# Attention over edges: VectorE sums the product before it builds the one-hot of nodes, and sets six constants instead of GpSimd

## The chip, the cores and the metric

The kernel runs on one core of a Trainium2 chip. The metric is the device time of one execution in microseconds (us); lower is better. TensorE does the matmuls, VectorE (DVE) and ScalarE (ACT) the elementwise work, GpSimd (POOL) here mostly issues gathers, SyncE (SP) the other DMAs.

## The reference, cut to what matters

The program is a stack of four graph layers on 3125 nodes of 128 features and 103125 edges (src, dst), sorted by dst. The first three layers sum neighbours' features; the change is in the last one, which is an attention over edges:

```python
Q = (x @ Wq + bq).reshape(n, H, DH); K, V = ...           # H = 8 heads of DH = 16
score = jnp.sum(K[src] * Q[dst], axis=-1) / np.sqrt(DH)
score = jnp.exp(jnp.clip(score, -5.0, 5.0))
wV = jax.ops.segment_sum(V[src] * score[..., None], dst, num_segments=n)
z = jax.ops.segment_sum(score, dst, num_segments=n)
h = layer_norm(x + (wV / (z[..., None] + 0.001)).reshape(n, D), gamma1, beta1)
h = h + jax.nn.relu(layer_norm(h, gamma2, beta2) @ Wo + bo)
```

## The kernel before, in words

The program builds tables of the edges, runs seven dense passes over 25 tiles of nodes, and then the function `attention`, which takes the last 1070 us or so of the profiled execution. `attention` works in 202 steps (`s`) of 512 edges, four chunks of 128; six steps make a group (`g`, `j` is the step's place in it), and a group owns a window of 128 nodes. The steps run in a loop of twelve, with the first twelve and the last ones written out. Each engine has its own program and they meet at semaphores. One step is:

- POOL (L1479) issues four indirect DMAs, one for each chunk, that gather the rows K and V of 128 source nodes into `rows_kv`, which has room for six steps. The row numbers are an SBUF operand, a column of `first_index` for the first five steps and of `index` (`a_index`) later. A gather waits until the product three steps back is done (`prod_done`), so that POOL runs at most some three steps ahead.
- TensorE (L1574) spreads the queries to the edges, into the PSUM bank `q_bank`, two steps ahead.
- DVE has five instructions. L1699, the product: `q_bank` times the K half of `rows_kv`, into `prod`. L1702, the one-hot of nodes `pick`: it compares the edge's node number (`rel_cols`, `a_rel`) with `iota`, for L1590. L1705, the sum over each head's 16 products, into `score`. L1710, the message of the step before: the V half of `rows_kv` times the exponentials in `msg`. L1715, the clip of this step's scores.
- ACT (L1536) takes the exponential of the clipped scores, and builds the one-hots of queries (L1510, L1517) and the indices of later gathers (L1502).
- TensorE (L1590) multiplies the transposed `pick` with `msg` and adds up in `acc_bank`, two steps behind.

Between steps DVE, once a group, compares `iota` with a shift (L1634), divides by the sum of weights, and does two layer norms (L1641 to L1688). SP loads, once a group, row numbers and queries.

Nearly all SBUF tiles of `attention` (`rows_kv`, `pick`, `msg`, `prod` and others) are pieces of one buffer that an earlier stage used, and the trace calls all of them `counts`; lines tell them apart. `first_wide` is `a_first`.

At the start of `attention`, POOL makes `iota` (L1460, L1462) and six constants (L1463 to L1469), and then begins to gather. The order in each engine's program is written out by hand; no planner moves anything.

Of the kernel before, what the change touches and what calls it, by code (L numbers as in the profile page):

```python
# [17 lines left out]
I32 = mybir.dt.int32  # L18
ALU = mybir.AluOpType
ACT = mybir.ActivationFunctionType  # L20
AX = mybir.AxisListType
ENG = mybir.EngineType

P = 128
# [4 lines left out]
DH = D // H  # L29
# [44 lines left out]
EPS_LN = 1e-05  # L74
# [1200 lines left out]
def attention(nc, t, v, counts):  # L1275
# [13 lines left out]
    with ExitStack() as ctx:  # L1289
        room = Room(counts)  # L1290
        sb, ps, sem = phase(nc, ctx)
# [5 lines left out]
        prod = room.take("prod", [P, WIDE])  # L1297
        queries = room.take("queries", [P, 2, QN, D], BF16)
        shift = room.take("shift", [P, 2, P])
        total = room.take("total", [P, 2, TW])  # L1300
# [7 lines left out]
        score, clipped = sb("a_score", [P, 2, GC * H]), sb("a_clipped", [P, 2, GC * H])  # L1308
# [6 lines left out]
        iota = sb("a_iota", [P, P])  # L1315
# [11 lines left out]
        wide_ld, q_ld, h_ld, x_ld = ([sem(f"{n}{i}") for i in range(2)] for n in ("a_wide_ld", "a_q_ld", "a_h_ld", "a_x_ld"))  # L1327
        out_st = sem("a_out_st")
        gathered = [sem(f"a_gathered{i}") for i in range(RG)]
        consts, lane_ready = sem("a_consts"), sem("a_lane")  # L1330
        index_ready, spread_ready, shift_ready = sem("a_index"), sem("a_spread"), sem("a_shift")
        q_done, prod_done, sum_done, clip_done, exp_done = (sem(f"a_{n}") for n in ("q_done", "prod", "sum", "clip", "exp"))
# [124 lines left out]

        @block.gpsimd
        def _(pool):
            nc.gpsimd.iota(iota[:, :].bitcast(I32), [[1, P]], base=0, channel_multiplier=0).then_inc(consts, 1)  # L1460
            pool.wait_ge(consts, 1)
            nc.gpsimd.tensor_copy(iota[:, :], iota[:, :].bitcast(I32)).then_inc(consts, 1)  # L1462
            nc.gpsimd.memset(total[:, 1, :], 0.0).then_inc(consts, 1)  # L1463
            nc.gpsimd.memset(ones_row[:, :], 1.0).then_inc(consts, 1)
            nc.gpsimd.memset(eps[:, :], EPS_LN).then_inc(consts, 1)
            nc.gpsimd.memset(one[:, :], 1.0).then_inc(consts, 1)

            nc.gpsimd.memset(five[:, :], 5.0).then_inc(consts, 1)
            nc.gpsimd.memset(thousandth[:, :], 0.001).then_inc(consts, 1)  # L1469

            def step(s, g, j):
                if sub(s):
                    (s - (RG - 2)).count(pool, index_ready, held)
                    (s - (RG - 1)).count(pool, msg_done, held)
                    (s - (LEAD_OF_GATHERS - 1)).count(pool, prod_done, held)
                    preloaded = s.k is None and s.c < RG - 1
                    for c in range(GC):
                        column = v.first_index[:, s.c * GC + c:s.c * GC + c + 1] if preloaded else index[:, j, c:c + 1]
                        nc.gpsimd.indirect_dma_start(rows_kv[:, j, c, :], None, v.kv,  # L1479
                                                     bass.IndirectOffsetOnAxis(column, 0)).then_inc(gathered[j], 16)  # L1480

            turn, turns = over_steps(step)
            with pool.Fori(0, turns) as k:
                turn(k)
            tail(step)
            chain = Chain(pool, pool_steps)
            chain.step(nc.gpsimd.memset(inv_root[:, :], -0.5))
            for g in range(NG - 2, NG):
                for i, (var, ready) in enumerate(((var1, rstd1), (var2, rstd2))):
                    pool.wait_ge(var, g + 1)  # L1490
                    chain.step(nc.gpsimd.tensor_scalar(stat[:, i, LOG:LOG + 1], stat[:, i, MV.start + 1:MV.stop], EPS_LN, None, ALU.add))
                    nc.gpsimd.tensor_tensor(stat[:, i, RSTD:RSTD + 1], stat[:, i, LOG:LOG + 1], inv_root[:, :],
                                            ALU.pow).then_inc(ready, 1)
# [65 lines left out]

        @block.tensor  # L1560
        def _(pe):
            pe.wait_ge(consts, 5)
            pe.wait_ge(w_ld, 96)

            def spread(s, g, j):

                if sub(s):
                    (s + 1).count(pe, spread_ready)
                    if j == 0:
                        pe.wait_ge(q_ld[g.slot()], (g.c // 2 + 1) * 16 * QN * PARTS if g.k is None else  # L1570
                                   g.k * (16 * QN * PARTS) + (g.c // 2 + 1) * 16 * QN * PARTS)
                    (s - (QB - 1)).count(pe, prod_done)
                    for c in range(GC):
                        ins = nc.tensor.matmul(q_bank[s.slot(QB)][:, c * P:c * P + P],  # L1574
                                               node_of_edge[0:PARTS * QW, g.slot(), (j * GC + c) * P:(j * GC + c) * P + P],
                                               queries[0:PARTS * QW, g.slot(), j * QN // GS, :], start=True, stop=True)
                    ins.then_inc(q_done, 1)

            def step(s, g, j):
                spread(s + QUERIES_AHEAD, g + (j + QUERIES_AHEAD) // GS, (j + QUERIES_AHEAD) % GS)  # L1580
                s2 = s - 2
                if sub(s2):
                    ga = g if j >= 2 else g - 1
                    if j == 2:
                        (ga - 1).count(pe, total_ready)
                    (s2 + 1).count(pe, msg_done)
                    (s2 + 1).count(pe, pick_done)
                    (s2 + 1).count(pe, exp_done)
                    for c in range(GC):
                        ins = nc.tensor.matmul(acc_bank[ga.slot()][:, 0:TW], pick[:, s2.slot(MR), c, :], msg[:, s2.slot(MR), c, :],  # L1590
                                               start=j == 2 and c == 0, stop=False)
                    ins.then_inc(agg_done, 1)
                g1, g2 = g - 1, g - 2
                ending = g.k is None and g.c == NG
                if j == (0 if ending else 1) and group(g1):
                    (g1 + 1).count(pe, shift_ready)
                    g1.count(pe, total_ready)
                    nc.tensor.matmul(acc_bank[g1.slot()][:, 0:TW], shift[:, g1.slot(), :], total[:, (g1 - 1).slot(), :],
                                     start=False, stop=True).then_inc(acc_done, 1)
                if j == 0 and group(g2):  # L1600
                    (g2 + 1).count(pe, n2_ready)
                    g2.count(pe, n2T_ready)
                    nc.tensor.transpose(t_bank[:, 0:P], n2[:, :], v.ident[:, :]).then_inc(t_done, 1)
                if j == 1 and group(g2):
                    (g2 + 1).count(pe, n2T_ready)
                    g2.count(pe, res_ready)
                    nc.tensor.matmul(c_bank[:, 0:D], n2T[:, :], wo[:, :], start=True, stop=False)
                    nc.tensor.matmul(c_bank[:, 0:D], ones_row[:, :], bo[:, :], start=False, stop=True).then_inc(c_done, 1)

            for i in range(QUERIES_AHEAD):  # L1610
                spread(Num(i), Num(0), i)
            turn, turns = over_steps(step)
            with pe.Fori(0, turns) as k:
                turn(k)
            tail(step)

        @block.vector
        def _(dve):
            chain = Chain(dve, dve_steps)
            dve.wait_ge(cols_ld, 32)  # L1620
            dve.wait_ge(consts, 8)
            chain.step(nc.vector.tensor_copy(query_lane[:, :], v.lane[:, :]))
            for n in range(1, PARTS):
                chain.step(nc.vector.tensor_scalar(over[:, :], v.lane[:, :], float(n * QW), float(-QW), ALU.is_ge, ALU.mult))
# [68 lines left out]
            def step(s, g, j):  # L1693
                s1 = s - 1
                if sub(s):
                    turn = (s.c // RG + 1) * 16 * GC
                    dve.wait_ge(gathered[j], turn if s.k is None else s.k * (PAIR // RG * 16 * GC) + turn)
                    (s + 1).count(dve, q_done)
                    nc.vector.tensor_tensor(prod[:, :].rearrange("p (c d) -> p c d", c=GC), q_bank[s.slot(QB)][:, :].rearrange("p (c d) -> p c d", c=GC),  # L1699
                                            rows_kv[:, j, :, 0:D], ALU.mult).then_inc(prod_done, 1)  # L1700
                    (s - (MR - 1)).count(dve, agg_done)
                    nc.vector.tensor_tensor(pick[:, s.slot(MR), :, :], rel_cols[:, bass.ds(s.value(GC), GC)].unsqueeze(2).to_broadcast([P, GC, P]),  # L1702
                                            iota[:, :].unsqueeze(1).to_broadcast([P, GC, P]), ALU.is_equal).then_inc(pick_done, 1)
                    (s + 1).count(dve, prod_done)
                    nc.vector.tensor_reduce(score[:, s.slot(), :], prod[:, :].rearrange("p (n d) -> p n d", d=DH), AX.X,  # L1705
                                            ALU.add).then_inc(sum_done, 1)
                if sub(s1):
                    (s1 + 1).count(dve, exp_done)
                    wide = msg[:, s1.slot(MR), :, :]
# [498 lines left out]
```

## Time and profile before

| | us |
|---|---|
| median of 3 runs | 2214.62 (2214.53 to 2216.07) |
| the profiled execution, whole | 2211.75 |
| its span, first to last instruction | 2210.0 |
| busy: PE / DVE / ACT / POOL | 1544.4 / 1430.3 / 1073.4 / 1210.7 |
| POOL's gathers (L1479, 788 of the 808) busy | 782.5 |

The busy times are sums over stages with different limits: DVE's 65% of the span has a stage near 90% at the start, and 60 to 70% in `attention`. In the page's 40 slices POOL is at 7 tenths in every slice from the start of the gathers to the end, with 3 tenths idle in each.

### The profile page before, as it was taken

Reading aid. Unit: us, or ns where it says so; the run is one execution under the profiler, and the core shown is the slowest. Engines: PE = TensorE matmul, PEld = TensorE weight load, DVE = VectorE, ACT = ScalarE, POOL = GpSimd, SP = SyncE. Lnnn points to the kernel's source line nnn. Section 1 sums busy time; section 2 is a strip of 40 time slices with the busy share of each in tenths; the row PEclk is TensorE's granted clock in tenths of the full one; section 3 lists DMA queues with packets and bytes.
Section 4 is the critical chain, followed back from the end, with each engine's and each line's share of the span. In section 5 each row is a group of like instructions: output and inputs, shape, how many; then the busy total and the mean of one; then the engine's idle time right before and its main releaser. Section 6 shows DMA issues by size and latency. Waiting matters only on the chain. (4 is left out here: it accounts for less than half of the span.)

```text
span 2210.0 us, 42037 instructions
## 1 busy us (share of the span) xinstructions
PE 1544.4 (70%) x7805; PEld 1039.9 (47%) x7805; DVE 1430.3 (65%) x3765; ACT 1073.4 (49%) x2519; POOL 1210.7 (55%) x1484
## 2 busy tenths in 40 slices
PE   2777776899999999999945455554555545555554
PEld 1222223465555666666634444544444445444453
DVE  8999996545656633335655666666666666666665
ACT  6788885434553422222234555455545545555442
POOL 6544444323544411111147777777777777777774
PEclk8555557999999999999965555555555565555555
DMA  4000001101111111102354444444444444444442
GB/s 146 0 0 0 0 0 46 47 28 45 53 49 54 55 35 30 32 28 75 104 169 122 143 139 139 123 140 141 141 132 128 139 140 132 128 141 139 140 123 62
DMA packets 161687, 192.75 MB, mean 87 GB/s; under 512 B 42581, under 2 KB 129750, under 8 KB 161366
## 3 DMA queue, kind: packets, MB, share of 16 engines
q0 software_dynamic: 38784, 105.96, 16.3%
q1 hardware_dynamic: 122838, 86.10, 12.5%
q8 instruction: 20, 0.33, 0.1%
q14 instruction: 45, 0.37, 0.1%
HBM read 163.23 MB, written 25.04 MB: 85 GB/s over the span
## 5 line engine op out<-in xcount | busy, mean ns | idle before, releaser
L1479 POOL DMA_INDIRECT counts<-keys_values,a_index x788 | 782.5, 993 | 240.1 <-issue 194.7
L1590 PE MATMUL acc_bank<-counts 128*128 128x136 f32 x1616 | 422.5, 440 | 480.1 <-DVE counts L1710 456.0
L895 PE MATMUL z_bank<-y_parts,counts 128*128 128x384 bf16 (+1 forms) x3658 | 640.4, 327 | 1.2 <-DVE y_parts L1231 0.6
L1590 PEld LDWEIGHTS acc_bank<-counts 128*128 128x128 f32 x1616 | 360.6, 318 | 530.2 <-DVE counts L1710 500.1
L895 PEld LDWEIGHTS z_bank<-y_parts,counts 128*128 (+1 forms) x3658 | 357.8, 98 | 227.9 <-issue 4.1
L1699 DVE TENSOR_TENSOR counts<-aq_bank,counts 128x512 f32<-128x512 f32 x202 | 139.6, 691 | 343.3 <-DMA counts<-keys_values,a_index 256.2
L1536 ACT ACTIVATE counts<-a_clipped 128x32 f32<-128x32 f32 x202 | 46.3, 229 | 513.8 <-DVE a_clipped L1715 512.5
L428 POOL TENSOR_TENSOR key_low_build<-iota_b_build,src_cols_build 128x768 bf16<-128x768 bf16 x102 | 155.6, 1526 | 158.8 <-DVE flat_build L506 144.3
L1122 DVE TENSOR_REDUCE z_sum<-z_bank 128x128 f32<-128x384 f32 x150 | 83.6, 557 | 163.9 <-PE z_bank L895 159.6
L524 DVE TENSOR_TENSOR counts<-share_build,counts 128x300 f32 x408 | 166.7, 464 | 6.7 <-PE share_build L602 5.1
L602 PE MATMUL share_build<-flat_build,src_tile_build 128*128 128x300 bf16 x408 | 116.8, 443 | 71.6 <-ACT src_tile_build L568 42.8
L506 DVE TENSOR_TENSOR flat_build<-iota_wide_build,src_cols_build 128x2400 bf16<-128x2400 bf16 x102 | 152.1, 1491 | 1.6
L1510 ACT ACTIVATE a_apart<-counts,a_query_lane 128x512 bf16<-128x512 bf16 x204 | 144.2, 707 | 12.5 <-DMA counts<-group_rel_rows 12.5
L602 PE MATMUL share_build<-flat_build,left_build 128*128 128x300 bf16 x408 | 116.7, 442 | 39.7 <-ACT left_build L568 38.9
L1517 ACT ACTIVATE counts<-a_apart,a_one 128x512 bf16<-128x512 bf16 x204 | 144.2, 707 | 0.2
L1710 DVE TENSOR_TENSOR counts<-counts 128x512 f32<-128x512 f32 x202 | 137.8, 682 | 0.0
L1702 DVE TENSOR_TENSOR counts<-a_rel,a_iota 128x512 f32<-128x512 f32 x202 | 137.5, 681 | 0.0
L1705 DVE TENSOR_REDUCE a_score<-counts 128x32 f32<-128x512 f32 x202 | 136.8, 677 | 0.0
L1574 PE MATMUL aq_bank<-counts 126*128 126x128 bf16 x808 | 120.8, 302 | 20.1 <-DMA a_beta<-in_L_gnn_beta 20.1
L1004 ACT ACTIVATE hT<-t_bank 128x128 f32<-128x128 f32 x175 | 48.5, 277 | 168.4 <-PE t_bank L870 163.7
L884 PE MATMUL d_bank<-weights,hT 128*128 128x256 f32 x350 | 114.1, 408 | 18.2 <-ACT hT L1004 17.9
L561 ACT ACTIVATE key_low_build<-key_low_build 128x768 bf16<-128x768 bf16 x102 | 86.0, 843 | 69.4 <-POOL key_low_build L428 69.4
(180 smaller groups left out, 2111.4 us busy)
## 6 DMA issues: line engine op xcount, KB each, us to landing
counts<-group_rel_rows SPq DMA_DIRECT2D x34, 768.0 KB
counts<-keys_values,a_index POOLq DMA_INDIRECT x788
self_term<-s_out SPq DMA_DIRECT2D x150, 64.0 KB, 1.6
s_in<-self_term SPq DMA_DIRECT2D x150, 64.0 KB, 1.8
counts<-query_parts SPq DMA_DIRECT2D x306, 10.5 KB
residual<-x_in SPq DMA_DIRECT2D x75, 64.0 KB, 1.6
counts<-counts SPq DMA_DIRECT2D x2, 1792.0 KB, 11.7
x_in<-in_x SPq DMA_DIRECT2D x50, 64.0 KB, 1.8
```

The costliest lines, as they stand in the source:

```text
L428: nc.gpsimd.tensor_tensor(square[:, g.slot(), :, :].rearrange("p (h c) n -> p h c n", h=2)[:, :, 0:BY_POOL, :], place.unsqueeze(1).unsquee ...
L506: nc.vector.tensor_tensor(right[:, g.slot(), :, :, :], iota_wide[:, :, :].unsqueeze(1).to_broadcast([P, 2, KW, 4]), keys.unsqueeze(2).to_b ...
L524: nc.vector.tensor_tensor(window, share[GB * j + i][:, 0:KW].rearrange("p (t w) -> p t w", w=WP), window, ALU.add).then_inc(column_sums, 1)
L602: ins = nc.tensor.matmul(share[j * GB + i][:, 0:KW], left[j][:, i % 2 * GB + c, :], right[:, j, i % 2, :, c], start=c % 2 == 0, stop=c % 2 ...
L895: return nc.tensor.matmul(bank(p, dt)[:, 0:width], counts[:, bass.ds(dt.value(P) + source * NA, P)], y3[(p - 1) % 2][:, source, 0:width], ...
L1479: nc.gpsimd.indirect_dma_start(rows_kv[:, j, c, :], None, v.kv, bass.IndirectOffsetOnAxis(column, 0)).then_inc(gathered[j], 16)
L1510: return chain.start(nc.scalar.activation(apart[:, s.slot(), :], rel_wide[:, g.slot(), j * GC * P:(j + 1) * GC * P], ACT.Square, bias=quer ...
L1517: nc.scalar.activation(node_of_edge[:, g.slot(), j * GC * P:(j + 1) * GC * P], apart[:, s.slot(), :], ACT.Relu, bias=one[:, :], scale=-1.0 ...
L1590: ins = nc.tensor.matmul(acc_bank[ga.slot()][:, 0:TW], pick[:, s2.slot(MR), c, :], msg[:, s2.slot(MR), c, :], start=j == 2 and c == 0, sto ...
L1699: nc.vector.tensor_tensor(prod[:, :].rearrange("p (c d) -> p c d", c=GC), q_bank[s.slot(QB)][:, :].rearrange("p (c d) -> p c d", c=GC), ro ...
L1702: nc.vector.tensor_tensor(pick[:, s.slot(MR), :, :], rel_cols[:, bass.ds(s.value(GC), GC)].unsqueeze(2).to_broadcast([P, GC, P]), iota[:, ...
L1710: nc.vector.tensor_tensor(wide[:, :, 0:D].rearrange("p c (h d) -> p c h d", h=H), rows_kv[:, (j - 1) % RG, :, D:2 * D].rearrange("p c (h d ...
```

## The change

Two edits in `attention`. In a DVE step the sum over the heads moves from behind the one-hot of nodes to ahead of it. And the six constants are set by DVE at the start of its program instead of by POOL; `iota` stays with POOL and gets a semaphore of its own, for which DVE waits; TensorE waits for all six constants instead of five of POOL's eight counts.

```diff
-            nc.gpsimd.iota(iota[:, :].bitcast(I32), [[1, P]], base=0, channel_multiplier=0).then_inc(consts, 1)
-            pool.wait_ge(consts, 1)
-            nc.gpsimd.tensor_copy(iota[:, :], iota[:, :].bitcast(I32)).then_inc(consts, 1)
-            nc.gpsimd.memset(total[:, 1, :], 0.0).then_inc(consts, 1)
...
-            nc.gpsimd.memset(thousandth[:, :], 0.001).then_inc(consts, 1)
-
+            nc.gpsimd.iota(iota[:, :].bitcast(I32), [[1, P]], base=0, channel_multiplier=0).then_inc(iota_ready, 1)
+            pool.wait_ge(iota_ready, 1)
+            nc.gpsimd.tensor_copy(iota[:, :], iota[:, :].bitcast(I32)).then_inc(iota_ready, 1)
...
-            pe.wait_ge(consts, 5)
+            pe.wait_ge(consts, 6)
...
             chain = Chain(dve, dve_steps)
+            nc.vector.memset(total[:, 1, :], 0.0).then_inc(consts, 1)
...
+            nc.vector.memset(thousandth[:, :], 0.001).then_inc(consts, 1)
             dve.wait_ge(cols_ld, 32)
-            dve.wait_ge(consts, 8)
+            dve.wait_ge(consts, 6)
+            dve.wait_ge(iota_ready, 2)
...
                     nc.vector.tensor_tensor(prod[:, :].rearrange("p (c d) -> p c d", c=GC), q_bank[s.slot(QB)][:, :].rearrange("p (c d) -> p c d", c=GC),
                                             rows_kv[:, j, :, 0:D], ALU.mult).then_inc(prod_done, 1)
+                    (s + 1).count(dve, prod_done)
+                    nc.vector.tensor_reduce(score[:, s.slot(), :], prod[:, :].rearrange("p (n d) -> p n d", d=DH), AX.X,
+                                            ALU.add).then_inc(sum_done, 1)
                     (s - (MR - 1)).count(dve, agg_done)
                     nc.vector.tensor_tensor(pick[:, s.slot(MR), :, :], rel_cols[:, bass.ds(s.value(GC), GC)].unsqueeze(2).to_broadcast([P, GC, P]),
                                             iota[:, :].unsqueeze(1).to_broadcast([P, GC, P]), ALU.is_equal).then_inc(pick_done, 1)
-                    (s + 1).count(dve, prod_done)
-                    nc.vector.tensor_reduce(score[:, s.slot(), :], prod[:, :].rearrange("p (n d) -> p n d", d=DH), AX.X,
-                                            ALU.add).then_inc(sum_done, 1)
```

The first place is DVE's program in the loop of steps, before; `a_prod` is the semaphore `prod_done`:

```order
L1699 TENSOR_TENSOR counts<-aq_bank,counts 128x512 [waits a_q_done]
L102 REGISTER_ALU
L1702 ISA [waits a_agg]
L1702 TENSOR_TENSOR counts<-a_rel,a_iota 128x512
L1705 TENSOR_REDUCE a_score<-counts 128x32 [waits a_prod]
L102 REGISTER_ALU
L1710 TENSOR_TENSOR counts<-counts 128x4x128 [waits a_exp]
L1715 SCALAR_TENSOR_TENSOR a_clipped<-a_score,a_five 128x32 [waits a_sum]
```

The same place with the change, where lines are numbered one higher from L1700 on:

```order
L1700 TENSOR_TENSOR counts<-aq_bank,counts 128x512 [waits a_q_done]
L1703 TENSOR_REDUCE a_score<-counts 128x32 [waits a_prod]
L102 REGISTER_ALU
L1706 ISA [waits a_agg]
L1706 TENSOR_TENSOR counts<-a_rel,a_iota 128x512
L102 REGISTER_ALU
L1711 TENSOR_TENSOR counts<-counts 128x4x128 [waits a_exp]
L1716 SCALAR_TENSOR_TENSOR a_clipped<-a_score,a_five 128x32 [waits a_sum]
```

The sum (L1703) now stands directly behind the product that it waits for, and the one-hot of nodes (L1706) directly in front of the message (L1711).

## Rows read from the trace of the kernel before

**Rows 1.** Groups by line and form, 1160 to 2183: busy us, mean ns, idle before

```profile
L1479 POOL DMA_INDIRECT counts<-keys_values,a_index x788 | 782.5, 993 | 240.1 <-issue 194.7 <-DVE counts L1699 40.8 <-ACT a_index L1502 3.7
```

**Rows 2.** Line L1479, same stretch: ns min/median/max, first and last start us

```profile
L1479 POOL DMA_INDIRECT counts<-keys_values,a_index x788: 942/946/1454, 1160.6 to 2181.9; - x197
```

**Rows 3.** Waits, same stretch: us in total, times, longest us

```profile
DVE counts L1699 <- DMA counts<-keys_values,a_index: 253.1, 117, 4.1
...
POOL counts L1479 <- issue: 195.0, 640, 0.3
...
POOL counts L1479 <- DVE counts L1699: 40.8, 134, 0.3
```

**Rows 4.** Timeline from 1518.8, DVE and POOL: start us, us, what, [idle before]

```profile
1518.79 0.69 DVE L1699 TENSOR_TENSOR counts<-aq_bank,counts 128x512 f32<-128x512 f32 x1 [1.68 <-DMA counts<-keys_values,a_index]
1519.40 0.68 DVE L1702 TENSOR_TENSOR counts<-a_rel,a_iota 128x512 f32<-128x512 f32 x1
1519.68 1.22 POOL L1479 DMA_INDIRECT counts<-keys_values,a_index  x1 [0.30 <-DVE counts L1699]
1519.99 0.68 DVE L1705 TENSOR_REDUCE a_score<-counts 128x32 f32<-128x512 f32 x1
1520.59 0.68 DVE L1710 TENSOR_TENSOR counts<-counts 128x512 f32<-128x512 f32 x1
```

**Rows 5.** Timeline from 2035.1, DVE and POOL

```profile
2035.15 0.73 DVE L1702 TENSOR_TENSOR counts<-a_rel,a_iota 128x512 f32<-128x512 f32 x1
2035.15 0.94 POOL L1479 DMA_INDIRECT counts<-keys_values,a_index  x1 [0.30 <-issue]
...
2036.40 0.73 DVE L1710 TENSOR_TENSOR counts<-counts 128x512 f32<-128x512 f32 x1
2036.40 0.95 POOL L1479 DMA_INDIRECT counts<-keys_values,a_index  x1 [0.30 <-issue]
```

**Rows 6.** Timeline from 1672.1, DVE and POOL

```profile
1672.10 0.18 DVE L1715 SCALAR_TENSOR_TENSOR a_clipped<-a_score,a_five 128x32 f32<-128x32 f32 x1
1672.11 0.99 POOL L1479 DMA_INDIRECT counts<-keys_values,a_index  x1 [0.30 <-issue]
1672.20 0.28 DVE L1634 TENSOR_TENSOR counts<-a_iota,a_shift_col 128x128 f32<-128x128 f32 x1
```

**Rows 7.** Timeline from 1298.4, DVE and POOL

```profile
1298.46 1.20 POOL L1479 DMA_INDIRECT counts<-keys_values,a_index  x1 [0.30 <-issue]
1298.56 0.28 DVE L1634 TENSOR_TENSOR counts<-a_iota,a_shift_col 128x128 f32<-128x128 f32 x1
```

**Rows 8.** Timeline from 1509.7, DVE: an instruction that waits for the one before

```profile
1509.75 0.29 DVE L1671 TENSOR_TENSOR counts<-counts,a_beta 128x128 f32<-128x128 f32 x1
1510.08 0.30 DVE L1672 BATCH_NORM_STATS2 a_stat<-counts 128x6 f32<-128x128 f32 x1
```

**Rows 9.** Timeline from 1505.9, DVE's products and POOL's gathers of three steps

```profile
1505.94 0.69 DVE L1699 TENSOR_TENSOR counts<-aq_bank,counts 128x512 f32<-128x512 f32 x1 [3.08 <-DMA counts<-keys_values,a_index]
...
1507.18 0.94 POOL L1479 DMA_INDIRECT counts<-keys_values,a_index  x1 [0.30 <-issue]
...
1510.64 0.69 DVE L1699 TENSOR_TENSOR counts<-aq_bank,counts 128x512 f32<-128x512 f32 x1
...
1512.18 0.94 POOL L1479 DMA_INDIRECT counts<-keys_values,a_index  x1 [0.30 <-issue]
...
1514.32 0.69 DVE L1699 TENSOR_TENSOR counts<-aq_bank,counts 128x512 f32<-128x512 f32 x1 [0.25 <-issue]
...
1515.93 0.95 POOL L1479 DMA_INDIRECT counts<-keys_values,a_index  x1 [0.30 <-issue]
```

**Rows 10.** Timeline from 1134.1, the start of attention: POOL and DVE

```profile
1134.14 1.24 POOL L1479 DMA_INDIRECT counts<-keys_values,first_index  x1 [0.19 <-issue]
...
1149.08 0.69 DVE L1699 TENSOR_TENSOR counts<-aq_bank,counts 128x512 f32<-128x512 f32 x1 [9.26 <-PE aq_bank L1574]
...
1150.58 0.94 POOL L1479 DMA_INDIRECT counts<-keys_values,first_index  x1 [1.43 <-DVE counts L1699]
```

## What the rows say the change will do

> **What bounds the kernel now.** I read the groups by line of the attention stage first, because the page gives POOL one and the same share in every slice of it; then the waits of that stage, and then the timeline, to see what stands beside a long gather and a short one. In the groups POOL's gathers are busy for 782.5 us and idle ahead of them for 240.1 [rows 1], together 1022.6 us, which is the time from the first of these gathers to the end of the last (1160.6 to 2181.9 and one gather, [rows 2]). So POOL is never without a gather to do: the idle time is 0.3 us ahead of each of the 788, and no wait of POOL, for DVE included, was longer than that [rows 3]. DVE on the other hand waited 253.1 us for gathers to land [rows 3]. The stage ends when POOL has issued its last gather; a change here is worth what it does to POOL.
>
> The reader is to see next that a gather takes 946 ns in the middle case but 993 ns in the mean [rows 1, 2]. The 47 ns, times 788, are 37 us that some gathers take longer. [Rows 4] show where they come from. The gather at 1519.68 begins 0.89 us after the product (L1699), in the middle of the one-hot of nodes (L1702, from +0.61 to +1.29), and takes 1.22 us, 0.27 too long. The one-hot ends 0.40 after the gather began. In [rows 7] a comparison (L1634) ends 0.38 after a gather began, and it takes 1.20 instead of 0.95; in [rows 6] a clip (L1715) ends 0.17 after, and it takes 0.99. All three fit one line: the gather loses the time from its start to the end of the DVE instruction, less 0.13 us. The three DVE instructions read two tensors from SBUF. Gathers that begin while the sum runs (L1705, one input), as the three of [rows 9] do at +1.24, +1.54 and +1.61, take 0.94 to 0.95. POOL's waits name the product as releaser of 134 gathers [rows 3]: these begin some 0.9 after a product, as in [rows 4], and 134 x 0.27 = 36 us is nearly all of the 37.
>
> A rule of the Trainium skill bears on this (SBUF — State Buffer, Who interferes with whom): a DVE instruction with two SBUF inputs gets in the way of a GpSimd instruction that reads SBUF, and the one that starts first has the shared ports for its whole length. The first half agrees with the 1.22 us of [rows 4], a gather whose row numbers lie in SBUF. The second half does not hold the other way round: where gather and one-hot begin together, at 2035.15, DVE is held for 0.05 us [rows 5], not for the gather's 0.94.
>
> **Does the message hold gathers too?** L1710 also reads two SBUF tensors, but with the present order few gathers begin inside it: one that was held by the one-hot is followed by the next just behind the message. [Rows 5] stand in for that case. There two gathers in a row begin with a one-hot and with a message, and both DVE instructions take 0.73 instead of the 0.68 of [rows 4]. They give way alike, so I take it that they hold alike.
>
> **Part 1, the order of the step.** With the change the sum waits for the product directly. An instruction that waits for the one before it begins 0.33 after the start of one of 0.29 [rows 8], 0.04 behind its end; without such a wait DVE begins the next 0.60 after the last, 0.08 before its end [rows 4]. From the product's start: product 0 to 0.69, sum 0.73 to 1.41, one-hot 1.33 to 2.01, message 1.93 to 2.61. Before, the one-hot stood at 0.61 to 1.29 and the message at 1.80 to 2.48, with the sum between them.
>
> The 134 steps like [rows 4]: the gather at +0.89 now falls into the sum and is free, and the next follows 0.95 + 0.30 = 1.25 later, at +2.14, inside the message. It loses 2.61 - 0.13 - 2.14 = 0.34 instead of 0.27. The loss moves from one gather to the next and grows by 0.07: 134 x 0.07 = 9.4 us. The next product still follows the landing of its last gather, which moves along, so that this repeats.
>
> The other 63 of 197 steps lose next to nothing now (37 - 36). Three of them stand in [rows 9]. The gather at +1.24 begins before the one-hot, which gives way; the next one, at +2.49, would lose 2.61 - 0.13 - 2.49, below zero: nothing. The one at +1.54 falls into the one-hot: 2.01 - 0.13 - 1.54 = 0.34. The one at +1.61 loses 0.27. Mean 0.20, and 63 x 0.20 = 12.8 us. From both sides: none of them hit, 0; all hit at the worst point, 0.68 - 0.13 = 0.55 each, 35 us. I take the mean of the three that I can see. The group of six steps from 1505.94, of which the other three are like [rows 4], gives 3 x 0.07 + 0.61 = 0.82, times 33 groups 27 us; the two ways differ only in how common these steps are.
>
> On DVE itself a step gets 0.12 longer (0.04 of wait and 0.08 of lost overlap). That is 24 us over 202 steps, hidden by the 253.1 us in which it waits for gathers: POOL needs 5 us for a step's four gathers, DVE 2.6 for its five instructions, and a gather waits for a product three steps back. Were that cover gone, it would cost those 24 us. Only behind the last gather does 0.12 count, once or twice: 0.2 us. What is queued behind the waiting sum is the one-hot, message and clip, and behind the message TensorE's L1590, which has been waiting for it anyhow.
>
> **Part 2, the constants.** POOL's first gather, at 1134.14, comes earlier by less than a microsecond. It gains nothing: POOL runs twelve gathers ahead, and then waits 1.43 us for the first product, which waits for TensorE at 1149.08 after DVE was idle for 9.26 us [rows 10]. The six constants on DVE fit into that idle time. 0 us; at the most 1 us earlier if the start counted, and 0.1 later.
>
> **Sum.** 9.4 + 12.8 + 0.2 = 22.4 us. The profiled execution took 2211.75 and would take 2234.2; the median of the runs is 2.87 above it, so 2214.62 + 22.4 = 2237 us.
>
> **Rivals.**
> *The message holds no gather* (faster). Then the 134 steps lose nothing: -36, and the others lose 12.8 at the one-hot: -23 us, 2191 us. For it: no row shows a gather held by a message. Against it: [rows 5], where the message gives way exactly as the one-hot does. It decides the sign, since 36 us hang on it.
> *One-hot and message hold as one* (slower still). They now stand next to each other, and the message begins 0.08 before the one-hot ends. If a gather that waits for the one-hot is not let in between, it waits 0.60 longer: 0.94 and 0.87 instead of 0.34 and 0.27, mean 0.60, 63 x 0.60 = 38, with the 9.4 and 0.2 some +48 us, 2262 us. For it: in [rows 7] a gather was held to the end of an L1634 that began 0.10 after it. Against it: in [rows 6] the gather lost only 0.04, up to the clip's end, although L1634 had begun before that end.
> *The order does not matter to POOL* (no change). The long gathers would have another cause, the 37 us would stay, and DVE's 0.12 is hidden: 2215 us. The same page of the Trainium skill reports a probe in which such a two-tensor instruction did not stall a DMA issued by GpSimd, and infers that making descriptors needs only the write ports; by that rule this rival would hold. Against it: three lengths that fit one line, in [rows 4, 6, 7].
>
> **How the numbers follow.** The forecast gets 0.80, "the message holds no gather" 0.10, "hold as one" 0.05, "does not matter" 0.05. The forecast's own range is from none of the 63 steps hit (+9.6: 2224) to all of them at the worst (+44: 2259). A little is added below, since phases shift when gathers do, and the range goes up to "hold as one": 2220 to 2262. Left out are the two cases below, 0.15, and the ends. A measurement of this kernel can tell 0.2%, 4.4 us, from no change. Slower: 0.80 + 0.05 = 0.85; same 0.05; faster 0.10.
>
> **What would show it.** In the profile after: the mean gather goes from 993 to about 1020 ns (22 us over 788); products release no more long gathers, and the long ones begin during the message or the one-hot; each ends 0.82 (0.95 - 0.13) after the instruction that held it; POOL's idle time stays at 0.3 each. The sum begins 0.04 behind the product. I am wrong if gathers that begin inside a message take 0.95, or if POOL shows waits over 0.3 us in the middle of the stage, which would mean that DVE has become late.

## The result, and the profile after

The kernel with the change takes 2236.94 us (2236.57 to 2239.78, 4 runs), the kernel before 2214.57 us: a ratio of 1.0107, 95% interval 1.0092 to 1.0122. The profiled execution has a span of 2237.9 us.

The groups of the attention stage, 1164 to 2211 (busy us, mean ns, idle before), to be held against [rows 1]:

```profile
L1472 POOL DMA_INDIRECT counts<-keys_values,a_index x788 | 804.1, 1020 | 240.1 <-issue 193.5 <-DVE counts L1700 41.4 <-ACT a_index L1495 5.2
...
L1703 DVE TENSOR_REDUCE a_score<-counts 128x32 f32<-128x512 f32 x197 | 135.2, 686 | 6.7
```

and the gathers' line by itself, against [rows 2] (ns min/median/max, first and last start):

```profile
L1472 POOL DMA_INDIRECT counts<-keys_values,a_index x788: 942/946/1445, 1166.1 to 2208.8; - x197
```

and the waits of the same stretch, against [rows 3]:

```profile
DVE counts L1700 <- DMA counts<-keys_values,a_index: 247.4, 113, 4.7
POOL counts L1472 <- issue: 194.1, 637, 0.3
...
POOL counts L1472 <- DVE counts L1700: 41.4, 136, 0.3
```

POOL's idle time is the same to 0.1 us, 240.1, and none of it is longer than 0.3. Its gathers are busy for 804.1 instead of 782.5 us: 21.6 us, about all of what the median lost (22.4). The middle gather still takes 946 ns, so the loss is again in some that are held. DVE waits for gathers as before; the sum's 0.04 us of wait is the 6.7 us ahead of L1703, and it costs nothing.

A step of the common kind in the timeline, DVE and POOL, to be held against [rows 4]:

```profile
1501.34 0.69 DVE L1700 TENSOR_TENSOR counts<-aq_bank,counts 128x512 f32<-128x512 f32 x1 [2.43 <-DMA counts<-keys_values,a_index]
1502.06 0.69 DVE L1703 TENSOR_REDUCE a_score<-counts 128x32 f32<-128x512 f32 x1
1502.23 0.95 POOL L1472 DMA_INDIRECT counts<-keys_values,a_index  x1 [0.30 <-DVE counts L1700]
1502.66 0.68 DVE L1706 TENSOR_TENSOR counts<-a_rel,a_iota 128x512 f32<-128x512 f32 x1
1503.26 0.68 DVE L1711 TENSOR_TENSOR counts<-counts 128x512 f32<-128x512 f32 x1
1503.48 1.28 POOL L1472 DMA_INDIRECT counts<-keys_values,a_index  x1 [0.30 <-issue]
```

The gather at +0.89 falls into the sum and takes 0.95. The next begins at +2.14 in the message, which ends at 1503.94, 0.46 later: 0.46 - 0.13 = 0.33 too long, as measured. A step of the other kind, against [rows 9]:

```profile
1485.85 0.69 DVE L1700 TENSOR_TENSOR counts<-aq_bank,counts 128x512 f32<-128x512 f32 x1 [1.76 <-DMA counts<-keys_values,a_index]
...
1487.18 0.68 DVE L1706 TENSOR_TENSOR counts<-a_rel,a_iota 128x512 f32<-128x512 f32 x1
1487.23 1.45 POOL L1472 DMA_INDIRECT counts<-keys_values,a_index  x1 [0.30 <-issue]
...
1487.78 0.68 DVE L1711 TENSOR_TENSOR counts<-counts 128x512 f32<-128x512 f32 x1
```

This gather begins 0.05 after the one-hot, which ends 0.63 after the gather's start: 0.63 - 0.13 = 0.50, measured 0.50. The message had begun at 1487.78, before the one-hot's end, and did not hold it a second time.

Counted over all 788 gathers, the message holds 146 by more than 0.02 us, 45.6 us together, and the one-hot 42, 13.1 us. Before, the one-hot held 143, 36.4 us, and the message none. In both traces each gather so held ends 0.82 us after an instruction of DVE, as the prediction has it (0.95 - 0.13), to within 0.02.

At the start of attention, against [rows 10]:

```profile
1138.65 1.24 POOL L1472 DMA_INDIRECT counts<-keys_values,first_index  x1 [0.29 <-issue]
...
1153.64 0.69 DVE L1700 TENSOR_TENSOR counts<-aq_bank,counts 128x512 f32<-128x512 f32 x1 [8.23 <-PE aq_bank L1567]
...
1155.14 1.33 POOL L1472 DMA_INDIRECT counts<-keys_values,first_index  x1 [1.50 <-DVE counts L1700]
```

POOL still waits 1.50 us for the first product. All of this lies 4.5 us later than before, and so do the stages ahead of it from some 400 us on, which the change does not touch; therefore the spans of the two profiled executions differ by more than the medians. Of their 27.9 us, 4.5 lie there, 1.0 in the first twenty gathers (four of them are held, the one at 1155.14 for 0.39), 21.6 in the other 788, and 0.8 behind the last.

### The profile page after: what moved, and what is told of

Read it like the earlier page. It is cut to its first block and busy times, and to the rows that moved or that the text cites. A ratio compares the mean times of both kernels' runs of the same rounds, so it can differ in the third digit from the quotient of the medians.

```text
span 2237.9 us, 42037 instructions
## 1 busy us (share of the span) xinstructions
PE 1554.7 (69%) x7805; PEld 1046.4 (47%) x7805; DVE 1443.1 (64%) x3771; ACT 1073.5 (48%) x2519; POOL 1232.5 (55%) x1478
## 5 line engine op out<-in xcount | busy, mean ns | idle before, releaser
L1472 POOL DMA_INDIRECT counts<-keys_values,a_index x788 | 804.1, 1020 | 240.1 <-issue 193.5
L1700 DVE TENSOR_TENSOR counts<-aq_bank,counts 128x512 f32<-128x512 f32 x202 | 139.7, 692 | 346.6 <-DMA counts<-keys_values,a_index 250.5
L1703 DVE TENSOR_REDUCE a_score<-counts 128x32 f32<-128x512 f32 x202 | 138.6, 686 | 6.9
L1711 DVE TENSOR_TENSOR counts<-counts 128x512 f32<-128x512 f32 x202 | 138.2, 684 | 0.0
L1706 DVE TENSOR_TENSOR counts<-a_rel,a_iota 128x512 f32<-128x512 f32 x202 | 137.8, 682 | 0.0
```

The costliest lines, as they stand in the source:

```text
L1711: nc.vector.tensor_tensor(wide[:, :, 0:D].rearrange("p c (h d) -> p c h d", h=H), rows_kv[:, (j - 1) % RG, :, D:2 * D].rearrange("p c (h d ...
```

## The experiments

The theory is that of the prediction: POOL bounds the stage, and a gather is held while DVE runs an instruction with two SBUF inputs; what counts is how many gathers begin inside such an instruction, and how early in it. The main rival is that DVE's step became 0.12 us longer and makes the product late. The experiments with an input in PSUM change the holds and leave DVE's step as long as it was; the doubled sum makes the step longer and moves the gathers out of the instructions that hold them; the others are halves of the change and a control. The table gives the mean length of a gather in the profiled execution, and what it says the holds cost: (mean - 946 ns) x 788. The ratios were estimated against runs of the kernel before that stood beside each experiment (medians 2214.24 and 2213.88), so that they are not exactly the quotients of the medians below.

| kernel | median us | ratio to before (95%) | mean gather ns | holds us | median less holds |
|---|---|---|---|---|---|
| before | 2214.57 | | 993 | 37.0 | 2177.6 |
| after | 2236.94 | 1.0107 (1.0092 to 1.0122) | 1020 | 58.3 | 2178.6 |
| order only | 2238.11 | 1.0102 (1.0087 to 1.0116) | 1024 | 61.5 | 2176.6 |
| constants only | 2212.93 | 0.9996 (0.9988 to 1.0005) | 992 | 36.2 | 2176.7 |
| two query banks | 2235.29 | 1.0098 (1.0081 to 1.0115) | 1019 | 57.5 | 2177.8 |
| one-hot from PSUM | 2222.87 | 1.0037 (1.0022 to 1.0051) | 1006 | 47.3 | 2175.6 |
| message from PSUM | 2186.86 | 0.9872 (0.9858 to 0.9887) | 960 | 11.0 | 2175.9 |
| both from PSUM | 2176.30 | 0.9836 (0.9819 to 0.9852) | 948 | 1.6 | 2174.7 |
| sum twice | 2194.43 | 0.9907 (0.9892 to 0.9921) | 966 | 15.8 | 2178.6 |
| message from PSUM, old order | 2218.62 | 1.0018 (1.0009 to 1.0028) | 1000 | 42.6 | 2176.0 |

The gathers' rows of the pages (busy us, mean ns, idle before), from "order only" to the last line of the table:

```profile
L1479 POOL DMA_INDIRECT counts<-keys_values,a_index x788 | 806.6, 1024 | 240.1 <-issue 192.3
L1472 POOL DMA_INDIRECT counts<-keys_values,a_index x788 | 781.6, 992 | 240.0 <-issue 197.4
L1473 POOL DMA_INDIRECT counts<-keys_values,a_index x788 | 803.2, 1019 | 240.2 <-issue 190.2
L1473 POOL DMA_INDIRECT counts<-keys_values,a_index x788 | 792.5, 1006 | 240.1 <-issue 194.7
L1474 POOL DMA_INDIRECT counts<-keys_values,a_index x788 | 756.4, 960 | 240.3 <-issue 153.4
L1474 POOL DMA_INDIRECT counts<-keys_values,a_index x788 | 747.0, 948 | 240.0 <-issue 160.2
L1474 POOL DMA_INDIRECT counts<-keys_values,a_index x788 | 761.4, 966 | 240.0 <-issue 166.0
L1481 POOL DMA_INDIRECT counts<-keys_values,a_index x788 | 787.9, 1000 | 240.1 <-issue 193.5
```

The last column is the main result. Over a range of 62 us the time less the holds stays within 4 us, whatever else an experiment did to DVE, ScalarE or the banks.

**The two halves of the change.** The first moves the sum in the kernel before:

```diff
+                    (s + 1).count(dve, prod_done)
+                    nc.vector.tensor_reduce(score[:, s.slot(), :], ...
                     (s - (MR - 1)).count(dve, agg_done)
                     nc.vector.tensor_tensor(pick[:, s.slot(MR), :, :], ...
-                    (s + 1).count(dve, prod_done)
-                    nc.vector.tensor_reduce(score[:, s.slot(), :], ...
```

Expected: 

> The sum ahead of the one-hot alone; the constants stay on GpSimd. Theory of the prediction (a gather waits while VectorE runs an instruction with two SBUF inputs): the whole loss is in the order, 2237 us +-3, gathers mean 1020 ns. Rival, the moved constants or the added wait at the start cost the time: 2214.6 us.

The second has the constants on DVE, in the old order:

```diff
-            nc.gpsimd.memset(total[:, 1, :], 0.0).then_inc(consts, 1)
...
+            nc.vector.memset(total[:, 1, :], 0.0).then_inc(consts, 1)
...
```

Expected: 

> The six constants on VectorE alone; the order of the step as before. Theory of the prediction: POOL starts its gathers under 1 us earlier and waits that much longer for the first product, so 2214.6 us, within 0.1%. Rival, the constants cost what was lost: 2237 us. If the early start counted, 0.5 us less.

Measured: 2238.11 and 2212.93 us. The order alone is the whole loss, the constants are worth nothing that can be measured.

**Is it the message that holds the gathers now?** In the changed kernel ScalarE writes the exponentials a second time, into a PSUM bank, and the message reads them there:

```diff
-    QB = 4
+    QB = 2
...
+                    nc.scalar.activation(w_bank[:, 0:GC * H], clipped[:, s.slot(), :],
+                                         ACT.Exp).then_inc(weight_done, 1)
...
+                    weight = w_bank[:, 0:GC * H].rearrange("p (c h) -> p c h", c=GC)
...
-                                            rows_kv[:, (j - 1) % RG, :, D:2 * D].rearrange("p c (h d) -> p c h d", h=H),
-                                            wide[:, :, D:TW].unsqueeze(3).to_broadcast([P, GC, H, DH]), ALU.mult).then_inc(msg_done, 1)
+                                            weight.unsqueeze(3).to_broadcast([P, GC, H, DH]),
+                                            rows_kv[:, (j - 1) % RG, :, D:2 * D].rearrange("p c (h d) -> p c h d", h=H), ALU.mult).then_inc(msg_done, 1)
```

Expected: 

> The changed kernel, with ScalarE writing the exponentials a second time into a PSUM bank from which VectorE's message reads them, so that the message has one SBUF input; for the bank, the queries have two banks instead of four. Theory: gathers that begin in the message are no longer held, the 150 long ones there (46 us) go, the 41 or so in the one-hot stay: 2191 us, mean gather about 963 ns. Rival, the time was lost because VectorE's step is 0.12 us longer and it comes late: the message takes as long as before, 2237 us.

Measured: 2186.86 us, 50 us below the changed kernel. The message takes as long as before, but a gather that begins 0.10 after it is free (timeline, DVE and POOL; `aw_bank` is the new bank):

```profile
1502.69 0.68 DVE L1717 TENSOR_TENSOR counts<-aw_bank,counts 128x512 f32<-128x512 f32 x1
1502.79 0.95 POOL L1474 DMA_INDIRECT counts<-keys_values,a_index  x1 [0.30 <-issue]
```

None of the 166 gathers that begin in the message alone is held. The 4 us below what was expected are at the one-hot, where in this run 23 gathers are held, 7.1 us, and not 41. So the hold needs the second SBUF input and not the instruction's length, and the rival "the message holds no gather" falls. The edit also exchanges the two inputs, as does that of the one-hot below, and no run exchanges them alone. That the exchange did it is unlikely: in the one-hot both inputs are spread out from smaller ones, in the message only the second, in the layer norms' multiplications neither, and all three hold gathers while both inputs lie in SBUF. The bank is paid for with two of the four query banks; the control leaves both new banks unused:

```diff
-    QB = 4
+    QB = 2
...
+        (i_bank,), (w_bank,) = ps("ai_bank", 1), ps("aw_bank", 1)
```

Expected: 

> The changed kernel with two PSUM banks for the queries instead of four and two banks left unused: the control for the kernels that use those banks. Theory: TensorE spreads queries a little later, which POOL, the bound, does not feel: 2237 us +-4. Rival, the fewer banks shift the product against the gathers and are themselves worth part of what the message in PSUM gave: well below 2237, say 2210.

Measured: 2235.29 us, as the changed kernel; the banks are not what gained.

**The one-hot.** With two query banks as well, `iota` is copied once into PSUM and the one-hot reads it there:

```diff
+            chain.step(nc.vector.tensor_copy(i_bank[:, 0:P], iota[:, :]))
...
-                    nc.vector.tensor_tensor(pick[:, s.slot(MR), :, :], rel_cols[:, bass.ds(s.value(GC), GC)].unsqueeze(2).to_broadcast([P, GC, P]),
-                                            iota[:, :].unsqueeze(1).to_broadcast([P, GC, P]), ALU.is_equal).then_inc(pick_done, 1)
+                    nc.vector.tensor_tensor(pick[:, s.slot(MR), :, :], i_bank[:, 0:P].unsqueeze(1).to_broadcast([P, GC, P]),
+                                            rel_cols[:, bass.ds(s.value(GC), GC)].unsqueeze(2).to_broadcast([P, GC, P]),
+                                            ALU.is_equal).then_inc(pick_done, 1)
```

Expected: 

> The changed kernel with iota copied once into a PSUM bank (two query banks), from which the one-hot reads it, so that the one-hot has one SBUF input. Theory: only the gathers held by the one-hot go free, 11.5 to 13.5 us of 60.7: 2224 us. Those of the message stay. Rival, VectorE's longer step costs: 2237 us.

Measured: 2222.87 us; 14 us less than with the change, 12 less than the control. A gather that begins 0.12 after the one-hot is free (DVE and POOL; `ai_bank` is the new bank), and so are all 42 that begin in the one-hot alone:

```profile
1519.33 0.68 DVE L1708 TENSOR_TENSOR counts<-ai_bank,a_rel 128x512 f32<-128x512 f32 x1
1519.45 0.95 POOL L1473 DMA_INDIRECT counts<-keys_values,a_index  x1 [0.30 <-issue]
```

That is near the prediction's second term, the gathers that fall into the one-hot (12.8 us), but it is not that term alone: in the control's trace the one-hot's holds are 8.2 us, and those of the message differ too (49.4 there, 46.8 here).

**The same edit in the old order.** The message reads from PSUM as above, again with two query banks, in the kernel before:

Expected: 

> The kernel before, old order, with the exponentials read from PSUM by the message (two query banks). Theory: in the old order the gathers are held by the one-hot and none by the message, so the edit that was worth 50 us with the new order is worth nothing here: 2214 us +-4. Rival, the gain of that edit was a faster message or a shorter VectorE step, whatever the order: 2164 us.

Measured: 2218.62 us, 4 us more than before and a little more than expected; the edit that gained 50 us with the new order gains nothing here. It has more long gathers (mean 1000 ns), and its waits name the product for 148 instead of 134 gathers (us, times, longest):

```profile
POOL counts L1481 <- DVE counts L1703: 45.1, 148, 0.3
```

The 4 us lie in the holds too (5.6 by the table): the one-hot holds 160 gathers, 42.5 us, and the message none. Why more gathers begin behind a product there, I did not test; the two banks have no control in the old order.

**More work on DVE, less time.** In the changed kernel the sum is done a second time, into a scratch tile, between the one-hot and the message:

```diff
+                    nc.vector.tensor_reduce(score_again[:, :], prod[:, :].rearrange("p (n d) -> p n d", d=DH), AX.X,
+                                            ALU.add).then_inc(again_done, 1)
...
+                    (s + 1).count(dve, again_done)
```

Expected: 

> The changed kernel, with the sum done a second time into a scratch tile between the one-hot and the message: 0.6 us of useless VectorE work in each of 202 steps, 121 us in all. Theory: the message then stands at 2.53 to 3.21 us after the product and the most common gathers, at 0.9, 2.15 and 3.4, miss both it and the one-hot; only the gathers in the one-hot (13 us) are still held: 2190 to 2196 us, faster than before although VectorE does more. Rival, VectorE's longer step is what costs: more than 2237 us, up to 22 x 0.72 / 0.12 = 132 us over before, 2347 us.

Measured: 2194.43 us. DVE does 0.6 us more in each of 202 steps and the kernel is 42 us faster than with the change, 20 us faster than before. The timeline shows why:

```profile
1491.61 0.69 DVE L1702 TENSOR_TENSOR counts<-aq_bank,counts 128x512 f32<-128x512 f32 x1 [1.82 <-DMA counts<-keys_values,a_index]
1492.34 0.69 DVE L1705 TENSOR_REDUCE a_score<-counts 128x32 f32<-128x512 f32 x1
1492.50 0.95 POOL L1474 DMA_INDIRECT counts<-keys_values,a_index  x1 [0.30 <-DVE counts L1702]
1492.94 0.68 DVE L1708 TENSOR_TENSOR counts<-a_rel,a_iota 128x512 f32<-128x512 f32 x1
1493.54 0.68 DVE L1710 TENSOR_REDUCE a_again<-counts 128x32 f32<-128x512 f32 x1
1493.75 0.95 POOL L1474 DMA_INDIRECT counts<-keys_values,a_index  x1 [0.30 <-issue]
1494.13 0.68 DVE L1715 TENSOR_TENSOR counts<-counts 128x512 f32<-128x512 f32 x1
...
1495.00 0.95 POOL L1474 DMA_INDIRECT counts<-keys_values,a_index  x1 [0.30 <-DVE counts L1715]
```

In this step one gather begins in each of the two sums and the third behind the message; none in the one-hot or the message. Over the whole trace the message holds none and the one-hot 53, 13.9 us, as expected (13). A longer step of DVE as the cause is ruled out.

**Both from PSUM.** Both edits in the changed kernel:

Expected: 

> The changed kernel with both, the one-hot reading iota and the message reading the exponentials from PSUM. Theory: nearly no gather is held (of the 60.7 us some 2 stay, for the layer norms' instructions): 2178 us, 1.6% faster than the kernel before. Rival, something else limits POOL once it issues without holds (landings, the product three steps back): 2190 us, with waits of POOL over 0.3 us.

Measured: 2176.30 us, 1.6% below the kernel before, and the best version here. Its gathers' line between 1160 and 2150, and POOL's waits between 1164 and 2150:

```profile
L1474 POOL DMA_INDIRECT counts<-keys_values,a_index x788: 942/946/1075, 1159.5 to 2145.3; - x197
```
```profile
POOL counts L1474 <- issue: 159.9, 525, 0.3
...
POOL counts L1474 <- DVE counts L1705: 39.9, 131, 0.3
POOL counts L1474 <- ACT a_index L1497: 38.1, 125, 0.3
```

The longest gather is 1.08 us where it was 1.45, and POOL still waits for nothing longer than 0.3: it issues 808 gathers one behind the other, and that is what bounds the stage now.

## Why the prediction was right

- *POOL bounds the stage, and DVE's longer step is hidden.* Right: POOL's idle time did not move (240.1), and the doubled sum, five times the 0.12, made the kernel faster.
- *The message holds gathers as the one-hot does.* This was the step on which the sign hung, and the rows before showed it only from the other side, by a message that gave way to a gather. Right: 1.28 us at 1503.48, and the PSUM message sets those gathers free.
- *The common steps lose 0.34 instead of 0.27, 9.4 us.* Right in mechanism and size: 0.33 in the step shown, and over the whole trace the main holds went from 36.4 us at the one-hot to 45.6 at the message, 9.2 more.
- *The other steps lose 12.8 us at the one-hot.* Right in size: 42 gathers lose 13.1 us there.
- *A held gather is let in between one-hot and message.* Right: of the 45 gathers that begin in the one-hot before the message has begun, none is held past the one-hot's end; "hold as one" would have made the one at 1487.23 longer by 0.60. The gather of [rows 7], which was held past a clip to the end of the comparison behind it, stays unexplained.
- *The constants cost nothing.* Right: 0.9996, interval 0.9988 to 1.0005.
- *The mean gather goes to about 1020 ns.* It is 1020. The sum (22.4 us) and the measured difference (22.4) agree better than the working deserves, and that is luck: the second term came from three steps, and the other way through the same rows gave 27 for both terms. The sum also has nothing for the first twenty gathers, which lost 1.0 us, and 0.2 for what lies behind the last gather, where the two profiles differ by 0.8; that stretch takes 27.2 to 28.6 us in the ten profiles, so that 0.2 can't be tested.

## What to carry to other kernels

Where GpSimd's queue of gathers is the bound, look at the length of each gather beside the VectorE instruction that runs at its start; the mean against the median tells at once how much is held, as long as fewer than half of them are. Feeding one input of the long VectorE instructions from PSUM gained 1.6% here against the kernel before, and a one-input instruction where the gathers begin gained 0.9%, although it was useless work. A longer VectorE step by itself cost nothing that could be seen in the table's last column: VectorE waited for gathers anyhow. An order of instructions that costs its own engine next to nothing can cost 1% through the engine beside it.

## What the runs showed of the hardware that was not expected

The hold is short on one side and long on the other: a VectorE instruction with two SBUF inputs lengthens a gather that begins in it by the time to its own end less 0.13 us, up to 0.50 us in the changed kernel, while a gather that comes first holds VectorE for 0.05 us ([rows 5]; no one-hot or message of any run is more than 0.07 us longer than the middle one of that run), though it goes on for 0.95. And between the one-hot and the message a gather gets through: VectorE had begun the second 0.08 us before the first one's end, and the gather at 1487.23 still was not held again. [Rows 7] show one case, of a clip and a comparison, where a gather was.
